# Moving the order of work in an attention and experts kernel: ScalarE's banks first, VectorE's addition a step later, relus over two banks

## The diff under test

ScalarE empties the two banks at the head of a step, each relu taken over key and query banks at once, and does its other items after. VectorE adds the parts of the tile one step later, at the head of its step. TensorE waits for both banks before it writes either. SyncE issues the loads of the experts' weights. The mean and variance of a tile are taken by VectorE (`bn_aggr`) where GpSimd combined them in several small operations, and normalizing is spread over three steps. The remaining part of the turned queries is split off two steps after the leading part in the last groups, additions come two steps later there, and scaling stands between the two additions. SyncE issues the loads of the first two expert blocks ahead of the last stores of attention.

```diff
-        WEIGH, SCALE, TURN, SPLIT, PROJECT, ADD = range(6)
-        STEADY = (7, 9, 11, 12, 13, 14)
-        LAST = (6, 9, 10, 11, 15, 16)
+        WEIGH, SCALE, TURN, LEAD, REST, PROJECT, ADD = range(7)
+        STEADY = (7, 8, 10, 11, 12, 13, 14)
+        LAST = (6, 9, 10, 11, 13, 15, 18)
...
 # SyncE
+            def load_ffn(c):
+                wait(sp, ffn_split, c - 1)
...
             for at in range(SLOTS):
+                if at == LAST_LOAD + 1:
+                    a_ended(sp)
+                    sp.wait_ge(table_ready, 4)
+                    step(0, range(2))
...
+                if at % 2 == 1 and at // 2 + 2 < CHUNKS:
+                    load_ffn(at // 2 + 2)
...
 # GpSimd
-                if at % TILES == 0 and at // TILES + 2 < GROUPS:
-                    inverse_deviation(at // TILES + 2)
+                if at % TILES == 3 and at // TILES + 3 < GROUPS:
+                    inverse_deviation(at // TILES + 3)
...
 # ScalarE
-            def key_parts(i):
-                act.wait_ge(zk_ready, i + 1)
+            def signed_parts(i):
+                act.wait_ge(z_ready, i + 1)
                 wait(act, kx_used, i - KRING + 1)
-                nc.scalar.activation(key_row(i), ps_k[:, 0:C], ACT.Relu, scale=-1.0).then_inc(kneg_ready, 1)
-                wait(act, kq_ready, i - 1)
-                nc.scalar.activation(positive[:, i % 2, 0], ps_k[:, 0:C], ACT.Relu).then_inc(kpos_ready, 1)
-
-            def query_parts_of(i):
-                act.wait_ge(z_ready, i + 1)
                 if i % TILES == 0:
                     wait(act, q_turned, HALVES * (i // TILES - QRING + 1))
-                nc.scalar.activation(query_row(i), ps_q[:, 0:C], ACT.Relu, scale=-1.0).then_inc(negative_ready, 1)
-                nc.scalar.activation(positive[:, i % 2, 1], ps_q[:, 0:C], ACT.Relu).then_inc(positive_ready, 1)
+                nc.scalar.activation(key_and_query(i), ps_kq[:, :, 0:C], ACT.Relu, scale=-1.0).then_inc(negative_ready, 1)
+                wait(act, kq_ready, i - 1)
+                nc.scalar.activation(positive[:, i % 2], ps_kq[:, :, 0:C], ACT.Relu).then_inc(positive_ready, 1)
...
             for at in range(SLOTS):
...
+                if at < TT:
+                    signed_parts(at)
+                    copy_logits(at)
+                    exponential(at)
...
                 if at < TT:
-                    if t == 0 and n + 1 < GROUPS:
-                        normalize(n + 1, 2)
-                    if t == 2 and n + 1 < GROUPS:
+                    if t == 1 and n + 1 < GROUPS:
                         leading_xn(n + 1)
                     if at % 2 == 0:
                         leading_ffn(at // 2)
-                    key_parts(at)
-                    copy_logits(at)
-                    query_parts_of(at)
-                    exponential(at)
-                    if at % 2 == 1 and at // 2 + 2 < CHUNKS:
-                        load_ffn(at // 2 + 2)
-                    if t == 3 and n + 2 < GROUPS:
-                        normalize(n + 2, 0)
+                    if t > 0 and n + 2 < GROUPS:
+                        normalize(n + 2, ((), (0,), (1, 2), (3,))[t])
...
 # VectorE
+                if 0 <= at - 1 < TT:
+                    key_query(at - 1)
...
-                for pair in range(2):
-                    g = attention(at, ADD, pair)
-                    if g is not None:
-                        add_attention(g, pair)
+                g = attention(at, ADD)
+                if g is not None:
+                    add_attention(g, 0)
+                g = attention(at, SCALE) if at >= TT else None
+                if g is not None:
+                    invert(g)
+                    scale(g)
+                g = attention(at, ADD, 1)
+                if g is not None:
+                    add_attention(g, 1)
...
-                    key_query(at)
-                    if t == 0 and n + 2 < GROUPS:
-                        tile_stats(n + 2, range(TILES - 1, TILES))
-                    if t == 3 and n + 3 < GROUPS:
-                        tile_stats(n + 3, range(TILES - 1))
+                    if t == 2 and n + 3 < GROUPS:
+                        tile_stats(n + 3, range(TILES))
+                        tile_moments(n + 3)
...
 # TensorE
             def keys_and_queries(i):
-                wait(pe, kneg_ready, i)
-                wait(pe, kpos_ready, i)
-                wait(pe, logits_copied, i)
-                project(i, ps_k[:, 0:KG], slice(0, KG)).then_inc(zk_ready, 1)
                 wait(pe, negative_ready, i)
                 wait(pe, positive_ready, i)
+                wait(pe, logits_copied, i)
+                project(i, ps_k[:, 0:KG], slice(0, KG))
                 project(i, ps_q[:, 0:C], slice(KG, KG + C)).then_inc(z_ready, 1)
...
-                    if t == 1 and n + 1 < GROUPS:
+                    if t == 0 and n + 1 < GROUPS:
                         turn(n + 1)
```

## The program it belongs to

```python
xn = _layernorm(x, axis=-1)                         # x: (4, 2048, 256)
# attention, 16 heads of 16, linear in T
q = jax.nn.elu(xn @ Wq.T + bq) + 1.0
k = jax.nn.elu(xn @ Wk.T + bk) + 1.0
v = xn @ Wv.T + bv
kv = jnp.einsum('bthd,bthe->bhde', k, v)
denom = jnp.einsum('bthd,bhd->bth', q, k.sum(axis=1))
out = jnp.einsum('bthd,bhde->bthe', q, kv) / jnp.clip(denom, 1e-06, None)[..., None]
attn = out @ Wo.T + bo
# experts: top 2 of 8, hidden width 512
probs = jax.nn.softmax(xn @ Wg, axis=-1)
topw, topi = jax.lax.top_k(probs, 2)
topw = topw / jnp.sum(topw, axis=-1, keepdims=True)
y = jnp.einsum('enf,efd->end', jax.nn.relu(jnp.einsum('nd,edf->enf', xn, W1)), W2)
x = x + attn + (sum over the two experts of topw * y)
```

## The kernel as it stood

| what | value |
|---|---|
| time, median of 3 (lowest to highest) | 915.7 us (913.1 to 916.77) |
| the profiled execution: time, span | 906.75 us, 905.0 us |
| PE, DVE, ACT, POOL busy, share of the span | 84%, 48%, 43%, 47% |
| 150 to 200 us: PE, DVE, ACT, POOL busy; PE clock | 38.09, 32.16, 28.33, 23.93 us; 0.86 |
| 420 to 440 us: PE, DVE, ACT, POOL busy; PE clock | 15.87, 4.15, 1.17, 0.00 us; 0.50 |
| 460 to 900 us (440 us): PE, DVE, ACT, POOL busy; PE clock | 427.88, 155.74, 175.47, 219.58 us; 0.99 |

### Its profile

One profiled execution on the slowest core, in us unless ns is written; L12 is line 12 of the kernel. 1 busy time (PEld: TensorE's weight loads), 2 busy tenths in 40 slices (PEclk: granted clock), 3 DMA queues, 4 the chain that ended last, 5 costly groups with the idle time before them and its releaser, 6 DMA issues.

```text
span 905.0 us, 19105 instructions
## 1 busy us (share of the span) xinstructions
PE 758.5 (84%) x5548; PEld 718.8 (79%) x5549; DVE 430.7 (48%) x1081; ACT 386.7 (43%) x922; POOL 424.2 (47%) x484
## 2 busy tenths in 40 slices
PE   5676686878786887577599999999999999999992
PEld 4575576767676776456599999999999999999992
DVE  4453557666767667865133333243333334333330
ACT  5666565555554653110043433443443443443441
POOL 5227775726272636600025455454636454544644
PEclk9988889889889988785599999999999999999997
DMA  5325553635364434432579999999999999999973
GB/s 174 99 77 163 167 179 126 195 125 188 116 201 142 160 129 139 149 104 94 188 228 250 261 262 252 247 267 251 267 253 259 248 260 269 239 270 247 267 199 41
DMA packets 86722, 175.33 MB, mean 194 GB/s; under 512 B 10898, under 2 KB 42644, under 8 KB 86676
## 3 DMA queue, kind: packets, MB, share of 16 engines
q1 hardware_dynamic: 52164, 127.64, 43.6%
q0 software_dynamic: 27168, 37.70, 20.5%
q10 hardware_dynamic: 7344, 9.44, 3.8%
HBM read 120.28 MB, written 54.46 MB: 193 GB/s over the span
## 4 chain that ended last, share of the span: by engine, by line
PE 65%; ACT 10%; DVE 9%; issue 6%; DMA 4%; POOL 3%; ACTq 1%; SPq 1%; POOLq 0%; DVEq 0%
PE ps_y L1105 21%; PE ps_h L1105 21%; PE ps_kq L1105 7%; PE ps_o L1105 5%; PE ps_x L1269 4%; PE ps_g L1146 3%; DMA xg<-rows_by_expert 2%; POOL rows_by_expert L550 2%; ACT xa L617 2%; ACT kqf L649 2%; DVE stats L770 1%; PE ps_t L1194 1%; ACT kqf L630 1%; PE ps_o L1211 1%; ACT qs L678 1%
## 5 line engine op out<-in xcount | busy, mean ns | idle before, releaser
L585 POOL DMA_INDIRECT out<-ys,token_u x142 | 220.9, 1555 | 300.1 <-issue 124.0
L1105 PE MATMUL ps_y<-w2s,hts 128*128 x1704 | 220.9, 286 | 0.0
L1105 PE MATMUL ps_h<-xgs,w1b 128*128 128x256 f32 x1704 | 214.5, 282 | 3.0 <-DVE xgs L1076 3.0
L1105 PEld LDWEIGHTS ps_h<-xgs,w1b 128*128 128x128 f32 x1704 | 207.8, 190 | 3.8 <-DVE xgs L1076 3.6
L1105 PEld LDWEIGHTS ps_y<-w2s,hts 128*128 128x128 f32 x1704 | 208.3, 191 | 0.0
L1105 PE MATMUL ps_kq<-wkq,xns 128*128 128x264 f32 (+1 forms) x768 | 127.6, 322 | 69.7 <-ACT logits L644 66.8
L1105 PEld LDWEIGHTS ps_kq<-wkq,xns 128*128 128x128 f32 x768 | 114.1, 215 | 79.5 <-ACT kqf L630 73.5
L550 POOL DMA_INDIRECT rows_by_expert<-xa,slot_u x124 | 128.7, 1038 | 83.1 <-DVE slot_u L858 48.1
L1081 DVE SCALAR_TENSOR_TENSOR hts<-ps_h,hts 128x512 fp32r<-128x512 f32 x142 | 97.4, 686 | 114.3 <-ACT hts L737 114.2
L743 ACT ACTIVATE ys<-ps_y,factor 128x256 f32<-128x256 f32 x142 | 59.6, 471 | 131.6 <-PE ps_y L1105 116.6
L737 ACT ACTIVATE hts<-ps_h 128x512 fp32r<-128x512 f32 x142 | 85.4, 602 | 43.5 <-PE ps_h L1105 43.5
(11 more groups left out here) (158 smaller groups left out, 757.3 us busy)
## 6 DMA issues: line engine op xcount, KB each, us to landing
w1b<-w_split SPq DMA_DIRECT2D x142, 512.0 KB, 5.5
xg<-rows_by_expert SPq DMA_DIRECT2D x71, 266.0 KB, 4.9
wraw<-in_L_ffn_W ACTq DMA_DIRECT2D x32, 256.0 KB, 3.2
w_split<-w1p SPq DMA_DIRECT2D x32, 256.0 KB
xr<-in_L_attn_x SPq DMA_DIRECT2D x32, 256.0 KB, 3.6
out<-xr SPq DMA_DIRECT2D x32, 256.0 KB, 2.1
xt<-in_L_attn_x SPq DMA_DIRECT2D x15, 512.0 KB, 3.9
out<-ys,token_u POOLq DMA_INDIRECT x142, 6.3
```

What stands on the lines that cost most here:

```text
L585: pool.indirect_dma_start(out_tokens, bass.IndirectOffsetOnAxis(ap=token_u[:, k, s:s + 1], axis=0), ys[:, k, s], None, compute_op=ALU.add) ...
L1105: ins = nc.tensor.matmul(out, stationary(s_), moving(m_), start=first and i == 0, stop=last and i == len(PASSES) - 1)
```

## On the chip

Run time went down by 8.1%.

The kernel after takes 840.08 us (median of four, 838.41 to 844.97), the kernel before 915.32 us beside it: a ratio of 0.9189, interval 0.9145 to 0.9232.

The account below looks back on a forecast made before the run. The prediction took the projection loop to be bound by a ring of engines and the expert phase by TensorE; 38 + 4 - 8 + 8 + 4 = 46 us saved gave about 870 us, range 848 to 893.

Parts of the forecast that it names:

- The sum: Over the whole kernel: 38 + 4 - 8 + 8 + 4 = 46 us saved, so about 870 us.
- TensorE would get 35 to 40 us back of the 60 us that it stood for the key bank: Projection loop: of TensorE's 60.0 us waiting for ScalarE to empty the key bank, 35 to 40 come back; 38 counted.
- The wait came from ScalarE's weight loads, and VectorE was late for the splits because it stood for the exponential: Projection loop: about 50 us of ScalarE's standing precedes weight loads; VectorE splits late, having stood for the same step's exponential.
- The 16.3 us: Projection loop: third row of ScalarE's standing, read as the same wait for VectorE's weight splits, since a load preceded it.
- The joined relus save ScalarE 15 us and give 4: Projection loop: joining relus saves ScalarE 0.24 us over 64 steps, 15 us, of which 4 us are counted as gain.
- the lost overlap of the two banks costs 8: Projection loop: TensorE refills neither bank until both are emptied, some 1.5 us late, mostly hidden; 8 us charged.
- The rival that made the change slower: Projection loop: lost bank overlap exposed every step, 96 us against some 80 gained, about 930 us; chance of slower 0.04.
- The last groups give 8 us: Tail, attention of the last groups: scaling queries ahead of the additions should give 8 us.
- The 15.0 us: Tail: TensorE's wait for scaled queries, 15.0 us, of which 8 us were expected back.
- The expert rows start 4 us earlier: Start of the experts: the first expert rows took 4.04 us to land on the ending chain; started earlier, they give 4.

## Afterwards

### Why the prediction missed the size

The direction and the places were right: the loop, the last groups and the start of the experts are where the time came from, and the expert phase changed little (2.4 us longer). The sum gave 46 us and 75 came. In the two traces, 67.5 us apart, the loop gave 48 us where 34 were forecast in sum, the last groups 18.5 us where 8 were, and the start of the experts 3.5 us where 4 were. The step that failed is the price of TensorE's removed waits: the sum counted the gaps alone, 42 us in the loop and the last groups, of which 37.7 us came, and put the granted clock at nothing. The clock rose, and another 29.3 us of TensorE's busy time went for the same number of matmuls. The main cause of the measured outcome is VectorE's addition of the keys' and queries' parts, moved to the head of the next step: in the kernel before, that move alone took 50 us off (859.29 against 908.86 us), and ended the projection loop at 299.4 us in place of 350.5 us. The order of the last groups' attention alone took 14 us off the same kernel (894.68 us). The two ratios multiply to 0.929 of the measured 0.919; the 1% between them, which the intervals of the ratios cover, is left for the rest, of which the earlier first expert rows are 3.5 us in the trace. The other changes in the loop bring nothing on top of the later addition, alone with which the loop ends 3 us earlier than in the changed kernel (299.4 and 302.5 us).

**TensorE would get 35 to 40 us back of the 60 us that it stood for the key bank: the term that failed, by its size.** Over the same 60 to 400 us the wait fell by 51 us, to 9.2 us, more than forecast. New waits took a part of it in the loop (12.5 us once for ScalarE's copy of sums, 6.3 us for the split of the turned queries), and TensorE's time not busy in the loop fell by 30.4 us, below the forecast. But its busy time for the same matmuls fell by 18.6 us as well, since the granted clock rose from 0.88 to 0.93. The sum had priced only the gaps. With the later addition alone it was the same: 28.0 us less not busy, and 23.1 us less busy at a clock of 0.93. Full speed is 2.4 GHz and the other level is 1.2 GHz. In the old trace, for instance, TensorE stood 4.47 us ahead of the twelve projections at 199.1 us, which then took 2.48 us, where the twelve at 207.2 us, with no such gap ahead, took 1.78 us. A gap can be paid twice, once as a wait and once in the matmuls behind it. No run takes gaps away at an unchanged clock, so how the gain divides is read from the traces alone. The Trainium skill, TensorE: Matmul & The Clock Gate, "What's actually happening", says that a hardware monitor sets the array's clock by how busy the engine has been recently. The traces agree in the two stretches where the gaps went, with the clock up in both. From 420 to 440 us of the old kernel they do not show it: TensorE was busy 15.87 us of 20 at a granted clock of 0.50, and had 0.80 from 350 to 400 us, busy 29.48 us of 50.

**The wait came from ScalarE's weight loads, and VectorE was late for the splits because it stood for the exponential: right, and the second half was the root.** The two remedies do not add up. Taking the loads off ScalarE alone was worth 32 us in the kernel before (879.32 against 911.02 us). Once VectorE adds later, that part is worth nothing: with the loads put back on ScalarE the kernel took 837.46 us, 0.919 of the kernel before, as the changed kernel's 0.9189. In the kernel before, for instance, VectorE stood 1.72 us for the exponential of a tile, added its parts and only then split the weights, while ScalarE stood 1.96 us ahead of its weight load. ScalarE's waits for the splits, 43.9 us in the loop before, are 3.8 us with the later addition alone. The 16.3 us that the trace put down to the key sums were most likely the same wait, as the prediction read them: with the loads off ScalarE that row is gone, and with the later addition alone it is 0.7 us. With the addition back in its old step and the rest kept, the kernel took 884.24 us and its loop was as long as before, in part through a new wait, 30.2 us of TensorE for the split of the turned queries. The Trainium skill, PSUM — Partial Sum Buffer, "Engine vs sequencer instructions", calls the queues of ScalarE, VectorE and GpSimd strict FIFO. The trace agrees: a load that needed a split held ScalarE 1.96 us, with normalized tiles ready behind it.

**The joined relus save ScalarE 15 us and give 4; the lost overlap of the two banks costs 8.** Four relus of 0.384, 0.378, 0.386 and 0.380 us became two of 0.597 and 0.592 us. The durations of successive relus overlap, so that the 0.34 us between the sums is not all saved: ScalarE's busy time is 373.6 us, and 383.6 us with separate relus, so 10.0 us were saved where 15 were forecast. None of it is seen at the end, where ScalarE stands 83.5 us for TensorE in the new loop. With separate relus, and each bank refilled by itself, the kernel took 831.33 us, 0.7% less than the 837.46 us measured beside it for the changed kernel with its weight loads back on ScalarE; the net loss of 4 us that the sum had for the two was of the right size (some 6 us), though the intervals overlap and the size is not settled. The rival that made the change slower, 1.5 us exposed in every step, did not occur: TensorE stood for the emptied banks 14.8 us in the whole loop, in 23 gaps. Its time was also added up wrong: the forecast's gains are 54 us and not 80, so 96 us exposed would have meant about 958 us and not 930.

**The last groups give 8 us: 18.5 us came.** The clock was left out here as well. TensorE stood 7.3 us less there, near the 8 forecast, and its busy time fell by 10.7 us as the clock rose from 0.71 to 0.85. That the order there does it, and nothing that the loop leaves behind, is shown by the order alone in the old kernel: 71 us in place of 85.5 from the last tile's logits to the last addition, again at 0.85, while the later addition alone left that stretch at 88 us with a clock of 0.68. The 15.0 us that the forecast went by were also only a part of the wait for scaled queries, since that row ended at 400 us: over the whole stretch it was 21.1 us, and is 10.6 us.

**The expert rows start 4 us earlier: 3.5 us came, by another way.** The load of the first expert rows still takes 4.23 us on the ending chain (4.04 before). It is issued at 369.70 us, beside the last addition (369.5 us), where it was issued 3.2 us after the end of that addition. SyncE's order holds it there, as the ending chain of the changed kernel shows (start, us, what):

```profile
359.92 3.02 DMA out<-xr
362.96 0.34 SPq L397
...
363.34 3.45 DMA out<-xr
366.81 0.34 SPq L397
...
369.70 4.23 DMA xg<-rows_by_expert
```

L397 issues the load of a buffer that a store must have emptied. SyncE waits twice for a store to land before it may load into the same buffer again, and only then reaches the expert loads.

### What to carry to other kernels

When several engines with fixed orders form a ring, look for the item that waits for a result of the same step, and put it one step later, at the head, where its data are there. Moving the item that waits because of it treats the consequence: here it brought part of the gain alone and nothing beside the first remedy, so the gains of such parts must not be added. Where TensorE stands in gaps of microseconds at a granted clock under 1, count the clock too: here 37.7 us of waits removed went with 29.3 us less of busy time.

### What was not expected

- In the kernel before, the last five rounds of twelve output matmuls, from 413.9 to 435.9 us, took 2.86 to 2.87 us each where others took 1.61 to 1.63 us. The four rounds from 422.3 us follow one another with only their bias matmul between, and the clock still stayed at 0.50 from 420 to 440 us. What kept it low there was not tried.
- A shorter ScalarE (10.0 us in all) was worth no more than the earlier start on the key bank and its refill by itself: with 10 us more of ScalarE work in the loop (186.51 against 176.65 us), the kernel with separate relus has the shorter loop, by 7 us.
- Without the later addition the new order in the loop costs time: with the weight loads on SyncE and the addition in the step of its tile, the loop ends at 321.3 us in the old order and at 350.1 us in the new one. Which of its parts does it (banks first, joined relus, statistics on VectorE, turning a step earlier) was not tried one by one.
- The changed kernel turned out to be indifferent to which engine issues 30 of the weight loads, although that alone was worth 3.6% before.
